# Field-interaction tower: look-up compares over two periods, another order on ScalarE, and the second dense layer one period later in another bank

**Profiler page.** The page is one execution under the profiler, slowest core; times in us unless marked ns, Lnnn a source line. Parts: engine busy times, 40 slices in busy tenths (PEclk is TensorE's granted clock), DMA queues, the critical chain, the costliest instruction groups (busy, mean ns, idle before and its releaser), DMA issues.

```text
span 853.6 us, 16758 instructions
## 1 busy us (share of the span) xinstructions
PE 701.3 (82%) x5568; PEld 599.1 (70%) x5568; DVE 641.9 (75%) x1061; ACT 541.6 (63%) x1163; POOL 498.5 (58%) x488
## 2 busy tenths in 40 slices
PE   1306867989799888989699887989699887999797
PEld 1305655878678777878578776878578776888686
DVE  4528789898769887798769887798779887788610
ACT  3015576777567684777567685777567685777642
POOL 6777777777777777647773777547773760000000
PEclk9998789999799997999899998999899998999799
DMA  6379896787929695697829695787929693654000
GB/s 169 55 152 249 153 173 144 143 155 149 151 55 148 149 152 122 135 146 159 152 53 151 143 160 112 139 150 150 160 49 142 152 151 96 141 140 124 1 5 1
DMA packets 209048, 109.46 MB, mean 128 GB/s; under 512 B 175596, under 2 KB 185001, under 8 KB 208886
## 3 DMA queue, kind: packets, MB, share of 16 engines
q1 hardware_dynamic: 193170, 104.52, 59.7%
q0 software_dynamic: 15488, 4.00, 6.2%
q10 hardware_dynamic: 356, 0.52, 0.3%
HBM read 99.00 MB, written 9.97 MB: 128 GB/s over the span
## 4 chain that ended last, share of the span: by engine, by line
PE 43%; DVE 21%; ACT 14%; issue 10%; SPq 5%; POOL 3%; DMA 3%; ACTq 0%; DVEq 0%; POOLq 0%
PE acc L780 13%; DVE lo L605 9%; PE mid L764 6%; PE px L736 5%; DVE ring L600 5%; PE acc L808 5%; PE px L737 4%; PE px L738 4%; ACT hi L430 4%; DVE onehot L573 4%; POOL emb L416 3%; ACT diag L515 3%; SPq L323 2%; SPq L345 2%; ACT sq L439 2%
## 5 line engine op out<-in xcount | busy, mean ns | idle before, releaser
L416 POOL DMA_INDIRECT emb<-in_tbl,idx x484 | 498.3, 1030 | 200.9 <-issue 145.2
L430 ACT ACTIVATE hi<-ring 128x512 fp32r<-128x512 f32 x384 | 229.5, 601 | 215.5 <-DVE ring L600 125.0
L605 DVE TENSOR_TENSOR lo<-ring,hi 128x512 fp32r<-128x512 f32 x384 | 263.1, 685 | 111.7 <-ACT hi L430 111.2
L600 DVE TENSOR_TENSOR ring<-ops 128x512 f32<-128x512 f32 x384 | 269.6, 702 | 44.7 <-DMA ops<-eT 26.9
L736 PE MATMUL px<-hi,w0h 128*128 128x512 f32 x384 | 160.0, 417 | 0.0
L780 PE MATMUL acc<-gram,w1T 128*128 128x128 f32 x1248 | 158.5, 278 | 0.2 <-ACT h L506 0.2
L780 PEld LDWEIGHTS acc<-gram,w1T 128*128 128x128 f32 x1248 | 149.4, 191 | 11.8 <-issue 8.3
L737 PE MATMUL px<-hi,w0l 128*128 128x512 f32 x384 | 153.1, 399 | 0.0
L738 PE MATMUL px<-lo,w0h 128*128 128x512 f32 x384 | 151.9, 396 | 0.0
L764 PE MATMUL mid<-diag,xT 64*128 64x160 f32 x1024 | 93.9, 326 | 57.9 <-ACT diag L515 34.7
L764 PEld LDWEIGHTS mid<-diag,xT 64*128 64x128 f32 x1024 | 78.1, 199 | 69.6 <-issue 64.9
(11 more groups left out here) (67 smaller groups left out, 627.3 us busy)
## 6 DMA issues: line engine op xcount, KB each, us to landing
ops<-eT SPq DMA_DIRECT2D x465, 156.0 KB
emb<-in_tbl,idx POOLq DMA_INDIRECT x484, 5.4
ops<-eT SPq DMA_DIRECT2D x155, 44.0 KB
eT<-emb SPq DMA_DIRECT2D x14, 312.0 KB
eT<-emb SPq DMA_DIRECT2D x14, 296.0 KB
idb<-in_idsT SPq DMA_DIRECT2D x16, 256.0 KB
w1T<-in_W1T SPq DMA_DIRECT2D x1, 2496.0 KB, 15.3
ops<-eT SPq DMA_DIRECT2D x24, 78.0 KB
```

What stands on the lines that cost most here:

```text
L416: pool.indirect_dma_start(out=emb[:, n, f, :], out_offset=None, in_=tables[f], in_offset=bass.IndirectOffsetOnAxis(ap=idx[:, n, f:f + 1], ...
L430: return act.activation(dst, src, ACT.Copy)
L600: dve.tensor_tensor(ring[c % RING][:, :], ops[:, b, n, columns(k)], ops[:, b, m, columns(k)], ALU.mult).then_inc(product, 1)
L605: dve.tensor_tensor(lo[:, c, :], ring[c % RING][:, :], hi[:, c, :].bitcast(F32), ALU.subtract).then_inc(lo_ready, 1)
```

**Starting point.**

- time, median of 3 runs: 855.83 us (854.39 to 856.68)
- the profiled execution's own time: 855.47 us
- its span: 853.6 us
- TensorE (PE) busy: 701.3 us, 82%
- VectorE (DVE) busy: 641.9 us, 75%
- ScalarE (ACT) busy: 541.6 us, 63%
- GpSimd (POOL) busy: 498.5 us, 58%
- mean granted TensorE clock: 0.95

**Computes.**

```python
e = jnp.stack([tbl_f[ids[:, f]] for f in range(39)], axis=1)      # (2048, 39, 16)
x, outs = e, []
for W in (W0, W1):                       # (128, 39*39), (128, 128*39)
    inter = (x[:, :, None, :] * e[:, None, :, :]).reshape(B, last * 39, 16)
    x = jnp.einsum('bid,hi->bhd', inter, W)
    outs.append(x.sum(axis=-1))
h = jnp.concatenate(outs + [dense_ctx], axis=1)                   # (2048, 272)
h = jnp.maximum(h @ W_top1 + b_top1, 0.0)                         # 512
h = jnp.maximum(h @ W_top2 + b_top2, 0.0)                         # 256
y = h @ W_top3                                                    # 1
```

**Change tried.** The eight compares of a look-up move from chunk places 2 to 5 of one VectorE period to one compare in each of places 0, 1, 3 and 4 of two periods. On ScalarE the squares for the next block move from behind hi 2 to behind diag and hi 3, and the x1 copy goes behind hi 4. VectorE's sq step and its two h1l steps move one place back. The second dense layer moves from period 5 (after correlate) to period 6 (before correlate), from acc[0] to acc[1]; the third moves from period 6 to 7. Their ScalarE steps, h2's relu and y's copy, move to the end of the same period, and the wait ahead of an even tile's contraction changes to h1_lo.

```diff
--- before.py
+++ after.py
@@ -58,11 +58,13 @@
 QB = GB // 2
 
 
+COMPARE_AT = {(0, 0): 0, (0, 1): 1, (0, 3): 2, (0, 4): 3, (1, 0): 4, (1, 1): 5, (1, 3): 6, (1, 4): 7}
+
 OUT1 = {(6, 0): (0, 0, 6), (6, 1): (0, 6, 13), (7, 0): (0, 13, 19), (7, 1): (0, 19, 26), (8, 0): (0, 26, 32), (8, 1): (0, 32, F),
         (9, 0): (1, 0, 6), (9, 1): (1, 6, 13), (10, 0): (1, 13, 19), (10, 1): (1, 19, 26), (11, 0): (1, 26, 32), (11, 1): (1, 32, F)}
 OUT0_AT, Z1_AT = (5, 9), (8, 11)
 
-L1_AT, L2_AT, L3_AT = 12, 13, 14
+L1_AT, L2_AT, L3_AT = 12, 14, 15
 DENSE_AT = 9
 DR = (0, 32, 64)
 KD = DR[2] + K0
@@ -395,7 +397,7 @@
                 there, s = of_pair(it, p, DENSE_AT)
                 if there:
                     load_dense(it, s)
-                there, s = of_pair(it, p, L3_AT + 1)
+                there, s = of_pair(it, p, L3_AT)
                 if there:
                     wait(sp, y_ready, count(it, 1, s + 1))
                     dst = out_t[it + s] if isinstance(it, int) else \
@@ -478,13 +480,8 @@
                     if mlp:
                         wait(act, out1_done, count(it, PAIR, PAIR * s + n + 1))
                         copy(z1h[:, n, :], acc[n][:, 0:TB]).then_inc(z1_hi, 1)
-                mlp, s = of_pair(it, p, L3_AT + 1)
-                if mlp:
-                    wait(act, l3_done, count(it, 1, s + 1))
-                    copy(y[:, :], acc[1][0:1, 0:ROWS2]).then_inc(y_ready, 1)
                 if more:
                     high(it, nxt, 2)
-                    square(it, nxt)
 
                 def first_relu(s, half):
                     wait(act, l1_done, count(it, 2, 2 * s + half + 1))
@@ -498,13 +495,6 @@
                 mlp, s = of_pair(it, p, L1_AT + 1)
                 if mlp:
                     first_relu(s, 1)
-                mlp, s = of_pair(it, p, L2_AT + 1)
-                if mlp:
-                    wait(act, l2_done, count(it, 1, s + 1))
-                    wait(act, stored, count(it, 16, 16 * s))
-                    for m in range(N2 // P):
-                        op = act.activation(h2[:, m, :], acc[0][:, m * ROWS2:(m + 1) * ROWS2], ACT.Relu, bias=bt2[:, m:m + 1])
-                    op.then_inc(h2_ready, 1)
                 if there or done:
                     wait(act, turned, count(it, PB, p + 1))
                 if done:
@@ -516,11 +506,12 @@
                     op.then_inc(diag_ready, 1)
                 if more:
                     high(it, nxt, 3)
+                    square(it, nxt)
+                    high(it, nxt, 4)
                 if there:
                     wait(act, layer0, count(it, PIECES * PB, PIECES * (k + 1)))
                     copy(x1[:, :], px[:, :]).then_inc(x1_ready, 1)
                 if more:
-                    high(it, nxt, 4)
                     high(it, nxt, 5)
                 mlp, s = of_pair(it, p, L1_AT)
                 if mlp:
@@ -537,6 +528,17 @@
                     copy(dst, src)
                     src = mid[:, 2, 0:2 * QB * J].rearrange("p (b j) -> p j b", j=J)
                     copy(gram[:, (kx // BLOCKS) % 2, :, b0 + 2 * n:b0 + BB], src).then_inc(gram_kept, 1)
+                mlp, s = of_pair(it, p, L2_AT)
+                if mlp:
+                    wait(act, l2_done, count(it, 1, s + 1))
+                    wait(act, stored, count(it, 16, 16 * s))
+                    for m in range(N2 // P):
+                        op = act.activation(h2[:, m, :], acc[1][:, m * ROWS2:(m + 1) * ROWS2], ACT.Relu, bias=bt2[:, m:m + 1])
+                    op.then_inc(h2_ready, 1)
+                mlp, s = of_pair(it, p, L3_AT)
+                if mlp:
+                    wait(act, l3_done, count(it, 1, s + 1))
+                    copy(y[:, :], acc[1][0:1, 0:ROWS2]).then_inc(y_ready, 1)
                 for n, at in enumerate(OUT0_AT):
                     mlp, s = of_pair(it, p, at)
                     if mlp:
@@ -643,7 +645,7 @@
                     multiply(it, k + 1, c + 2 - CH)
 
             for c in range(CH):
-                if c == 3:
+                if c == 4:
                     square_low(0, 0)
                 make(0, 0, c, True)
 
@@ -653,12 +655,13 @@
 
                 for c in range(CH):
                     if more:
-                        if c == 3:
+                        if c == 4:
                             square_low(it, k)
                         make(it, k, c, after)
-                    hot_, t = ahead(it, p, 1)
-                    if hot_ and c >= 2:
-                        compare(it, t, 0, range(2 * c - 4, 2 * c - 2))
+                    for (at, place), chunk in COMPARE_AT.items():
+                        now, t = ahead(it, p, at)
+                        if now and c == place:
+                            compare(it, t, 0, (chunk,))
                     look, t = ahead(it, p, 2)
                     if look and c == 3:
                         keep_looked(it, t, 0)
@@ -675,7 +678,7 @@
                                               ALU.subtract).then_inc(z1_lo, 1)
                     for half in range(2):
                         mlp, s = of_pair(it, p, L1_AT + 1)
-                        if mlp and c == (1, 4)[half]:
+                        if mlp and c == (2, 5)[half]:
                             wait(dve, h1_hi, count(it, 2, 2 * s + half + 1))
                             m = slice(2 * half, 2 * half + 2)
                             dve.tensor_tensor(h1l[:, m, :], acc[half][:, :].rearrange("p (m b) -> p m b", b=ROWS2),
@@ -775,7 +778,10 @@
                         wait(pe, gram_kept, count(it, PB, BLOCKS * (t + 1)))
 
 
-                        wait(pe, (h2_ready, y_ready)[t % 2], count(it, 1, t // 2))
+                        if t % 2 == 0:
+                            wait(pe, h1_lo, count(it, 2, t - 1))
+                        else:
+                            wait(pe, y_ready, count(it, 1, t // 2))
                     for j in range(j0, j1):
                         op = pe.matmul(acc[t % 2][:, 0:TB], w1T[:, j, :], gram[:, t % 2, j, :], start=(j == 0), stop=(j == F - 1))
                     if j1 == F:
@@ -805,7 +811,7 @@
                         w = slice(m * P, (m + 1) * P)
                         for c in range(N1 // P):
                             for n, (wt, x) in enumerate(((wt2h, h1h), (wt2l, h1h), (wt2h, h1l))):
-                                op = pe.matmul(acc[0][:, m * ROWS2:(m + 1) * ROWS2], wt[:, c, w], x[:, c, :],
+                                op = pe.matmul(acc[1][:, m * ROWS2:(m + 1) * ROWS2], wt[:, c, w], x[:, c, :],
                                                start=(c + n == 0), stop=(c == N1 // P - 1 and n == 2))
                     op.then_inc(l2_done, 1)
 
@@ -825,10 +831,10 @@
                     if now:
                         first_dense(s, place)
                     now, s = of_pair(it, p, L2_AT)
-                    if now and place == 1:
+                    if now and place == 0:
                         second_dense(s)
                     now, s = of_pair(it, p, L3_AT)
-                    if now and place == 1:
+                    if now and place == 0:
                         third_dense(s)
 
                 if there:
```

**After the run.** Run time went down by 6.0%.

The changed kernel takes 804.2 us (803.28 to 805.3), the kernel before, run beside it, 856.25 us: 52.05 us less, ratio 0.9395 (0.9374 to 0.9417). The forecast was 804 us, 786 to 830.

The account below looks back on a forecast made before the run. TensorE was taken to bound the kernel on average. Gains of 4.0 + 1.6 + 1.3 + 1.0 - 1.6 = 6.3 us, plus 1.4 (compares), about 7.7 us a body, gave about 52 us: 804 us, range 786 to 830.

Parts of the forecast that it names:

- Those three terms: Second dense layer, a period later: h1l wait of 4.0 us gone, full clock 1.6 us, next correlate's 1.3 us wait covered.
- The diag wait: Period 5, before the correlate matmuls: with the two squares (about 1.0 us of ScalarE) behind diag, 3.0 us shrinks to about 2.0.
- The x1 copy: Behind hi 3, both squares and hi 4, it frees px at about 418, not 416.4; next period starts about 1.6 us later.
- The feared other side: x1 copy late in all 64 periods by about 1.1 us; 70 us come back, about 872 us; slower by over 0.3%: 0.05.
- The sum: Per body: net 6.3 us from dense move, diag and x1 copy, plus 1.4 us from the compares, about 7.7 us.
- 6.3 had been counted: Net gain a body before the compares: 4.0 + 1.6 + 1.3 + 1.0 - 1.6 us.
- The squares' order: Two squares, about 1.0 us of ScalarE, go behind diag; the only gain claimed is about 1.0 us at the diag wait.
- The compares: They made the 14.5 us period late by 2.8 us; spread over two periods, half is counted, 1.4 us a body.
- a cost that the forecast had named for the period before: Spread compares still load the period before, which has no slack at 9.7 us, so only half of 2.8 us counts.
- The premise: Compares taken as 7 us of VectorE in one period, making the 14.5 us period late by 2.8 us.
- a little under seven bodies: Number of full bodies that gain about 7.7 us each, since start and drain have no such overlap: about 52 us.

**Why the prediction was right in its total, and where it was not.**

**The main cause, as forecast.** The dense layers' move is the largest part: with it alone the kernel took 822.65 us against 855.41 for the kernel before, 32.8 us less, where the whole change gave 52.05. In the kernel before, TensorE came to the second dense layer in period 5 and waited 4.0 us for h1l, the low part of the first dense layer's output, which VectorE makes behind ScalarE's relu and its own chunks and compares; then the first sixteen of the layer's 24 matmuls ran at half the clock (twelve to all of them in other bodies). One period later h1l has long been there: in the kernel after there is no wait before the layer, it takes about 2.9 us instead of 4.5, and it covers the 1.3 us that the next correlate had waited. Those three terms, 4.0, 1.6 and 1.3 us a body, came out as forecast, though alone the move gave 4.8 us a body: behind the 3.0 us wait for diag, which it leaves, the correlate or the start of period 6 then ran at the lower clock. The relu was done at 414.4 us and VectorE began h1l at 420.8, so what TensorE waited for was mostly a late place in VectorE's program; making h1l earlier in period 5 is another cure, which no run here tried.

**The diag wait.** Moving the two squares for the next block behind diag, ScalarE's operand for the correlate, was to shorten a 3.0 us wait to about 2.0; it is 1.66 us. Right in kind, the gain 0.4 us too small.

**The x1 copy: right size, wrong releaser.** The forecast said that period 6 would start about 1.6 us late because the x1 copy now comes behind the squares and hi 4. The new wait is 1.48 us, but it ends with VectorE's step for the squares, sq (to 399.4), not with the x1 copy (done at 398.9). The kernel with only the squares moved and x1's copy left in its old place took 836.7 us, against 838.1 with both moved (on another chip, ratios 0.9781 and 0.9787): in the kernel before, the copy's place costs nothing measurable. In the changed kernel no run put the copy back alone; by the trace it was done 0.5 us before the wait ended. The feared other side, every period late by 1.1 us and 872 us in all (804 and the 70 us named make 874), did not come: in periods 0, 1, 3 and 7 of the kernel after TensorE starts without a wait.

**The clock at the start of period 6: missed.** The sum took back 1.6 us because the second layer no longer starts cold, but let nothing else start cold. In the kernel after TensorE idles 1.66 us, does 1.36 us of correlate, idles 1.48 us, and the next seven matmuls come 0.43 us apart instead of 0.23; the granted clock of that period is 0.89. Of the two levels, 1.2 and 2.4 GHz, these seven run at the lower. The Trainium skill, page "TensorE: Matmul & The Clock Gate", section "Wait — 56ns, not 53.3ns?", has 426.7 ns between the starts of two 512-column matmuls on a cold array and 215.7 ns on a warm one; the 0.43 us here agree, the 0.23 us of this kernel are slightly longer. From the sq matmul to the turn it takes 3.98 us (399.42 to 403.40) instead of the usual 2.3: 1.7 us a body, so the low clock moved to other matmuls rather than going away. This is the main reason why periods 5 to 7 together gave 5.3 us (41.91 and 36.59), where 6.3 had been counted; 0.4 us more at diag made up for part of it.

**The squares' order: a gain not seen.** The forecast credited the squares' move only in period 5. Moved alone on the kernel before, with VectorE's own step for them, the squares gave about 18.5 us (836.72 against 855.18), 1.0 us each in periods 2 and 6: neither hi 3 on ScalarE nor lo 3 on VectorE stands behind them any more, so lo 3, the look-up's sum behind it and the correlate behind that all come 1.0 us sooner; the correlate's wait for the sum went from 1.78 to 0.79 us. In the whole change the order is worth less, about 8 us (813.44 us with the old order put back), since in period 6 the second dense layer already covers that wait. The forecast had put the 14.5 us of period 2 down to the compares alone, and that was wrong.

**The compares.** The forecast counted 1.4 us a body. Spread alone on the kernel before they gave 1.1 us (95.82 and 94.69), 7.4 us in all (848.04 against 855.41): period 2 was 1.55 us shorter, and 0.7 us came back in periods 1 and 4, a cost that the forecast had named for the period before. In the changed kernel they are worth more: with the compares put back into one period it took 814.95 us, about 10.9 us longer. Period 2 is 2.2 us shorter than in the kernel before, compares and squares together. The premise was misread: the forecast had the compares as 7 us of VectorE in one period, but the eight of one look-up take 3.5 us; 7 us are both look-ups of a body.

**The sum.** Per body 7.7 us were forecast and 7.1 measured (95.82 and 88.69). A low clock of 1.7 us left out, and 0.4 us in periods 1 and 4, stand against about 0.8 us more in period 2, 0.4 at diag and 0.1 at the start of period 6; the remaining 0.2 to 0.3 us are not assigned. The forecast then counted its 7.7 us in a little under seven bodies, 52 us. That count was a little too small: the 49.8 us by which the last period starts earlier are seven bodies' worth (42.7 us in bodies 2 to 7, the rest in the first and the last), and the 52.05 us between the medians 7.3. At 7.1 us a body the forecast's own count would have given 48 us and a time near 808 us. So that 804 us was hit to the microsecond is partly luck: a gain per body too large met a count too small, and within the body errors of either sign cancelled in part. The parts alone add to 57.5 us (32.8, 17.3 and 7.4) and the whole has 52: among other overlaps, the dense layers' move and the squares' both remove the wait in period 6.

**What to carry to other kernels.**

When an engine waits for a value made in the same period, look first for work with ready data that can stand ahead of it, or move the consumer one period on; here that alone gave 3.9%. On an engine that runs in the order written, an operation whose result is needed last should stand last: for each operation, ask who waits for the ones behind it, on the next engine and the one after. And when a wait is shortened but not removed, look at the clock of what follows it before counting the gain.

**What the runs showed of the hardware.**

- Where the clock falls differs between bodies of one kernel with the same waits, so one body is no measure of a wait behind it. In the kernel before, the sixteen correlate matmuls of period 5, behind a wait of 2.95 us, took 2.51 us in one body, and the h1l wait behind them was 2.86 us; in the next, behind 3.04 us, they took 1.36 us, and the h1l wait was 4.00 us.
- Two shorter waits close together lowered the clock too: in the kernel after, 1.66 us, then 1.36 us of correlate, then 1.48 us, and the matmuls behind came 0.43 us apart.
- The number of matmuls at the lower clock varies in the same way: seven or nine convolve matmuls in period 6 with the compares not spread, 15.85 or about 16.9 us for that period.
- ScalarE and VectorE held up whole chains behind operations that were not urgent. The Trainium skill, page "PSUM — Partial Sum Buffer", section "Engine vs sequencer instructions", calls the queues of ScalarE and VectorE strict FIFO; by that rule hi 3 could not pass the squares, and the trace agrees: in the kernel before it starts at 477.90, behind diag, though VectorE had written its product by 476.2.
- GpSimd has less to spare now while it gathers. Its waits for the indices fell from 55.7 to 3.8 us. Two lines of the waits of the kernel after, over the whole span:

```profile
POOL emb L418 <- issue: 146.1, 479, 0.3
...
POOL emb L418 <- DMA idx<-in_ids: 3.8, 4, 2.9
```

With 516.4 us busy and 146.1 us of issue for 484 gathers, one costs 1.37 us. A body needs 62, about 85 us of its 88.7; in the kernel before it was 82 us (498.3 and 145.2 us for 484) of 95.8. The chain of work that ended last runs through gathers up to about 157 us in the kernel after and only up to 39 us before, which fits the small gain of the first body, 3.8 us. This is read and worked out from the profiles; no run here tested it.
